# Six split slots and four raw slots in a streamed graph network kernel

**Profile.** One profiled execution on the slowest core, in us unless ns is written; L12 is line 12 of the kernel. 1 busy time (PEld: TensorE's weight loads), 2 busy tenths in 40 slices (PEclk: granted clock), 3 DMA queues, 4 the chain that ended last, 5 costly groups with the idle time before them and its releaser, 6 DMA issues. The chain is left out here.

```text
span 1591.6 us, 19318 instructions
## 1 busy us (share of the span) xinstructions
PE 1552.4 (98%) x6862; PEld 1240.9 (78%) x6862; DVE 1223.7 (77%) x1547; ACT 935.5 (59%) x1424; POOL 526.1 (33%) x285
## 2 busy tenths in 40 slices
PE   8999999899999999999999999999999999999997
PEld 6787887678887788878888778886888877777876
DVE  6889977886667746587564687669776689999998
ACT  6865655654557545575554565546455446667775
POOL 0149997699830936219351000001000011000000
PEclk9999999999999999999999999999999999999999
DMA  9976655664557646585455575565656578999995
GB/s 373 385 271 235 236 202 202 246 222 162 209 212 275 226 160 212 185 298 204 165 206 206 205 252 212 210 211 211 256 197 227 194 317 355 334 328 366 377 373 193
DMA packets 57245, 394.21 MB, mean 248 GB/s; under 512 B 6528, under 2 KB 7168, under 8 KB 10176
## 3 DMA queue, kind: packets, MB, share of 16 engines
q1 hardware_dynamic: 55728, 390.42, 67.0%
q0 software_dynamic: 560, 1.84, 0.3%
q10 hardware_dynamic: 864, 0.72, 0.1%
HBM read 390.86 MB, written 2.10 MB: 247 GB/s over the span
## 5 line engine op out<-in xcount | busy, mean ns | idle before, releaser
L641 DVE TENSOR_TENSOR mat_lo<-raw,mat_hi 128x1024 fp32r<-128x1024 f32 x716 | 1013.1, 1446 | 320.9 <-ACT mat_hi L520 219.6
L520 ACT ACTIVATE mat_hi<-raw 128x1024 fp32r<-128x1024 f32 x588 | 612.9, 1057 | 307.3 <-PE part L923 187.4
L492 POOL TENSOR_TENSOR row_sums<-row_sums,raw 128x512 f32<-128x512 f32 x256 | 494.9, 1933 | 347.9 <-DMA raw<-stream 322.1
L921 PE MATMUL acc<-mat_hi,u_hi 128*128 128x512 f32 x1432 | 584.9, 408 | 18.4 <-DVE mat_lo L641 15.6
L923 PE MATMUL acc<-mat_hi,u_lo 128*128 128x512 f32 x1432 | 558.7, 390 | 0.0
L922 PE MATMUL acc<-mat_lo,u_hi 128*128 128x512 f32 x1432 | 558.6, 390 | 0.0
L921 PEld LDWEIGHTS acc<-mat_hi,u_hi 128*128 128x128 f32 x1432 | 269.4, 188 | 97.6 <-issue 41.9
L922 PEld LDWEIGHTS acc<-mat_lo,u_hi 128*128 128x128 f32 x1432 | 269.7, 188 | 63.8 <-issue 12.0
L923 PEld LDWEIGHTS acc<-mat_hi,u_lo 128*128 128x128 f32 x1432 | 269.3, 188 | 56.9
L921 PE MATMUL part<-mat_hi,u_hi 128*128 128x512 f32 x576 | 236.1, 410 | 0.1
L922 PE MATMUL part<-mat_lo,u_hi 128*128 128x512 f32 x576 | 224.9, 390 | 0.0
(11 more groups left out here) (76 smaller groups left out, 589.4 us busy)
## 6 DMA issues: line engine op xcount, KB each, us to landing
raw<-stream SPq DMA_DIRECT2D x367, 1024.0 KB, 5.1
x_res<-stream SPq DMA_DIRECT2D x16, 256.0 KB, 6.5
out_blocks<-sum_n POOLq DMA_DIRECT2D x7, 256.0 KB, 5.2
raw<-stream SPq DMA_DIRECT2D x2, 512.0 KB, 5.6
w<-weights ACTq DMA_DIRECT2D x1, 448.0 KB, 8.7
out_blocks<-sum_n SPq DMA_DIRECT2D x1, 256.0 KB, 2.0
b_rows<-row_biases ACTq DMA_DIRECT2D x3, 64.0 KB, 12.7
w<-weights SPq DMA_DIRECT2D x1, 64.0 KB, 2.0
```

The costliest lines, as they stand in the source:

```text
L492: nc.gpsimd.tensor_tensor(row_sums[:, here], row_sums[:, here], raw_of(g)[:, t * BLOCK:(t + 1) * BLOCK], ALU.add).then_inc(row_added, 1)
L520: nc.scalar.activation(mat_hi[:, split_slot(g), :], raw_of(g), ACT.Copy).then_inc(hi_done, 1)
L641: nc.vector.tensor_tensor(mat_lo[:, split_slot(g), :], raw_of(g), mat_hi[:, split_slot(g), :].bitcast(f32), ALU.subtract).then_inc(lo_done, 1)
L921: nc.tensor.matmul(target[:], high[:, tile(jt)], hi, start=start, stop=False)
```

**Starting point.**

- median of 3 runs: 1593.34 us (1593.11 to 1593.97)
- profiled execution: 1593.57 us, span 1591.6 us
- TensorE matmul busy: 1552.4 us, 98%
- VectorE busy: 1223.7 us, 77%
- ScalarE busy: 935.5 us, 59%
- GpSimd busy: 526.1 us, 33%
- HBM read: 390.86 MB

**Task.**

```python
def reference(x, adj, ...):
    # _L0: three rounds, of which v is returned
    u = x
    for _ in range(3):
        v = mlp(adj @ u, uv weights)      # three layers with leaky_relu
        u = mlp(adj @ v, vu weights)
    x = layernorm(x + v)
    # _L1: A = adj + I, degree = A.sum(1)
    x = layernorm(x + (d^-0.5 * A * d^-0.5) @ x @ W.T + b)
    # _L2: the same normalised matrix, then W, bias and relu
    x = layernorm(x + relu(A_norm @ (x @ W) + b))
    # _L3: transpose, scaled by the column sums
    x = layernorm(x + (adj.T @ x) / adj.sum(0)[:, None])
    return x
```

**Patch.** Two constants: one raw slot (a whole load, 8 KB in each partition) is given up, and one split slot (a granule of `mat_hi` and `mat_lo`, 4 KB each in each partition) is added. `granules_at` follows `SPLIT_SLOTS`, so the place of each split in the order of ScalarE, VectorE and GpSimd moves too.

```diff
-RAW_SLOTS = 5
-SPLIT_SLOTS = 5
+RAW_SLOTS = 4
+SPLIT_SLOTS = 6
```

**After the run.** Run time went up by 0.95%.

The kernel became slower: 1610.32 us (1607.76 to 1612.62) against 1593.22 us (1591.73 to 1593.97), ratio 1.0095, 95% interval 1.008 to 1.011. All ratios here are of this kind, each to the kernel before on the same chip; per cent are turned into us at 1593 us, so 0.95% is 15.1 us, where the two medians differ by 17.1 us. The profiled execution has a span of 1609.4 us, 17.8 us more.

The account below looks back on a forecast made before the run. The prediction took TensorE to bound the kernel nearly everywhere. Losses of 5 us at unsplit loads and 3 us at row sums, less 3 us saved by the split granule, gave +5 us: 1598.5 us, range 1586 to 1612.

Parts of the forecast that it names:

- one more split granule counted as a reserve alone: Where TensorE starves for split granules: one more granule could cover any single wait on mat_lo; 3 us saved.
- the waits of which the forecast spoke: TensorE's 24 waits on mat_lo, 15.6 us in all, longest 1.4 us, said to cluster where VectorE is nearly fully busy.
- the 223 and 137 waits of ScalarE for a split slot: From 400 to 800 us, TensorE always busy: splits already run as far ahead as slots allow; a sixth only moves that wait.
- The unsplit loads: Just before VectorE's full stretch: they hold raw slots until TensorE is through; two chain transfers grow, 5 us lost.
- The row sums: GpSimd's row sums hold raw slots, 128.3 us in 25 waits; 3 us lost on their stretches, such as 300 to 400 us.

**Why the prediction had the right side and too small a size.**

**The main cause.** The change loses most of its time in the second convolution (13.3 of 17.8 us in the profiles), where eight of the kernel's ten loads that TensorE reads unsplit hold their raw slots until it is through. Two things meet: a raw slot fewer, with which ScalarE waits far longer for transfers (85.0 us with the raw slot given up alone, before 13.8 us), and the new place of every split in the fixed order of ScalarE and VectorE, one granule earlier, so that tail work stands behind a split whose data have not landed. With the splits put back to their old places, and four raw and six split slots kept, the loss fell from 0.95% to 0.17% (1597.69 us). With all loads split, the same change lost nothing (1615.13 us with five raw and five split slots, 1612.93 us with four and six), but there TensorE already waits for splits in that stretch, 15.7 us against 2.7 us, so this run points to the unsplit loads and does not prove them.

**The sum as measured,** one step after the other, in per cent of 1593 us: one raw slot fewer +0.59% (9.4 us); a sixth split slot in the old order, with four raw slots, from +0.59 to +0.17%, so -0.42% (6.7 us); its order, from +0.17 to +0.95%, so +0.78% (12.4 us). Together +0.95%, 15.1 us; the forecast was +5 us, 1598.5 us, and the time 1610.32 us, near the upper end of the range of 1586 to 1612 us. The three steps add up whatever they are, and their sizes depend on their order. Taken the other way, the sixth slot in the old order with five raw slots gives -0.22%, its order +0.41%, and the raw slot last +0.76%. So neither half is the larger by itself: the raw slot and the order cost about 0.4% each beside the sixth slot, and some 0.4% more when they meet. The intervals of the single ratios are 0.1 to 0.2% to either side.

**The step that failed: one more split granule counted as a reserve alone.** The forecast gave it 3 us saved, for shorter waits of TensorE for `mat_lo`. With the order unchanged it saves about that or more: 3.5 us at five raw slots (0.22% of 1593 us, in a kernel that also leaves out four loads of weights and biases), 6.7 us at four. But the slot count also sets where each split stands in the engines' order, and that had no price in the sum. It costs 6.5 us at five raw slots (0.41%) and 12.4 us at four, so a sixth split slot with no raw slot given up, with the same loads left out, still took 1598.39 us, 0.19% more than before. The trace after shows how, at one tail: VectorE idle for 4.56 us ahead of one split, the norm's statistics and `out_t` behind it, and TensorE idle for 3.56 us until `out_t` came. The Trainium skill, PSUM — Partial Sum Buffer, section Engine vs sequencer instructions, says that the queues of ScalarE, VectorE and GpSimd are strictly first in, first out; this trace agrees, as those statistics had their operand at 1291.8 us and ran at 1298.63 us, behind the split.

**What the earlier place did to the waits.** The reserve and the order are not free of each other: the waits for `mat_lo`, 15.6 us before, are 17.8 us with four raw and six split slots in the old order and 8.6 us in the new. It is the earlier place that shortened the waits of which the forecast spoke, and the same place that lengthened the waits for `out_t` at the tails, from 2.6 to 11.5 us.

**Two rows read too far.** The forecast put the waits for `mat_lo` where VectorE is busy for 19.7 to 19.8 us of 20, by a row from 1380 to 1400 us. Of the 24 waits six, 2.7 us in all, lie between 1320 and 1420 us; the other 18, 12.9 us, lie before 1260 us, and in the 20 us ahead of 15 of these VectorE was busy for less than 19 us. And the 223 and 137 waits of ScalarE for a split slot, which it placed between 400 and 800 us, are those of the whole span; 20 and 43 of them lie there.

**The unsplit loads: the right place, too small a size.** The forecast let two transfers on the chain, of 4.92 and 10.00 us, grow by up to 2.7 us each, 5 us in all. With one raw slot fewer and all else as before, the loss between the records at 1265 and 1368 us of the kernel before is 9.3 us (10.5 less 1.2). The chain didn't keep its two transfers: with that slot fewer it went through five in that stretch (7.09, 7.44, 4.90, 7.18 and 7.25 us). Two of them were asked for when TensorE was through with an unsplit load, three when VectorE had split a load. That each held slot set the next transfers back fits this, and is argued, not shown.

**The row sums: a term that measured nothing.** The forecast put 3 us on GpSimd's hold of raw slots. That hold did grow, from 128.3 to 241.3 us of waits of the queue that asks for transfers (222.8 us with the raw slot given up alone), but the changed kernel was 1.7 us ahead at 940 us, when the counted sweeps were over, and TensorE was busy for 94.65 us between 300 and 400 us against 94.89 before. So these later requests cost nothing that the profile shows.

**Left open:** the waits were not split into those of the order and those of the raw slot, as each makes the other longer: the order costs 0.41% with five raw slots and 0.78% with four. How far waits like the one shown make up the 12.4 us is argued from this one tail and from the total of such waits of TensorE for `out_t`, 11.5 us with the change against 2.6 us in the old order. They are not all of it: the profiles in the new and the old order are 5.4 us apart at 1265 us already, ahead of most unsplit loads, a further 6.1 us by 1368 us and 3.3 us behind it. At five raw slots no profile shows where the old order gains, as the one taken (1596.75 us) is the slowest of eleven runs; it loses 4.9 us between 870 and 890 us, where the granted clock was 0.71 against 0.91 in the kernel before, with TensorE busy throughout in both. Nor was it looked into what costs the late 5 us that the change loses without unsplit loads.

**What to carry to other kernels.**

In a kernel with hand-placed work, the depth of a buffer is two choices: how much may be held, and where each fill stands in the order of an in-order engine; price them apart, and when a slot is added, try the old order first and see what it brings (here, with five raw slots and some small loads left out, -0.22% in place of +0.19%). Where one consumer releases a buffer late (here raw slots under unsplit loads), look for the transfers behind it on the chain before taking a slot away: here 14.9 us of transfer on the chain became 29.4 us. A grown wait of a transfer queue is not a loss by itself; ask whether the data land before their first use.

**What the runs showed that was not expected.**

A release that was late for almost twice as long in total (row sums, 241.3 us of waits) left no trace in the time, while a single VectorE wait of 4.56 us in the wrong place left TensorE idle for 3.56 us and its matmuls at 0.63 us in place of 0.39 us for the next 3 us. And the waits for which the larger reserve was meant fell to about half only in the order that made the kernel slower.
